# Alternating the projections, values and turned outputs between two PSUM banks

## What was changed

Keys go to bank x % 2 of `ps_m` and queries to the other bank (x being the unit they are for), value block kc to bank kc % 2, turned outputs of unit x to bank x % 2, and the output projection of unit 14 to bank 1, all others to bank 0. TensorE's waits are rewritten so that each waits for the last reader of the bank it now writes. No operation is added, left out or put at another place of its engine's program.

```diff
--- before.py
+++ after.py
@@ -188,7 +188,7 @@
             return high(blocks(x, i + NB - 1, 1)), k_lo[:, x % 3, i, :]
 
         def proj_bank(x, which):
-            return (ps_s, ps_o, ps_m)[x][:, which, :] if x < 3 else ps_m[:, 0, :]
+            return (ps_s, ps_o)[x][:, which, :] if x < 2 else ps_m[:, (x + which) % 2, :]
 
 
         def max_banks(x, t):
@@ -201,7 +201,10 @@
             return gl[:, k % RING, :] if k % CH == 0 else a32[:, k % 3, :]
 
         def wo_bank(x):
-            return ps_m[:, x == X - 1, :]
+            return ps_m[:, x == X - 2, :]
+
+        def turn_bank(x):
+            return ps_m[:, x % 2, :]
 
         def up_bank(k):
             return (ps_z if k < 2 else ps_s)[:, k % 2, :]
@@ -216,7 +219,7 @@
         def v_bank(g, kc):
             if g == 0:
                 return (ps_m if kc < 2 else ps_z)[:, kc % 2, :]
-            return ps_m[:, 1, :]
+            return ps_m[:, kc % 2, :]
 
         def adds_up(x):
             return x % 2 == 1 or x == X - 2
@@ -369,7 +372,7 @@
                 act.wait_ge(S["oT"], x + 1)
                 if x > 1:
                     act.wait_ge(S["wo"], x // 2)
-                act.activation(oT_hi[:, x % 2, :], ps_m[:, 0, :], ACT.Copy).then_inc(S["oTh_ok"], 1)
+                act.activation(oT_hi[:, x % 2, :], turn_bank(x), ACT.Copy).then_inc(S["oTh_ok"], 1)
 
             def route_exp(b):
                 act.wait_ge(S["diff_ok"], b + 1)
@@ -604,7 +607,7 @@
 
             def o_lo(x):
                 dve.wait_ge(S["oTh_ok"], x + 1)
-                nc.vector.tensor_tensor(oT_lo[:, x % 2, :], ps_m[:, 0, :], oT_hi[:, x % 2, :], ALU.subtract).then_inc(S["oTl_ok"], 1)
+                nc.vector.tensor_tensor(oT_lo[:, x % 2, :], turn_bank(x), oT_hi[:, x % 2, :], ALU.subtract).then_inc(S["oTl_ok"], 1)
 
 
             def output_bias():
@@ -898,9 +901,9 @@
                     if kc > 0:
                         ins.then_inc(S["scores"], 1)
 
-            def turn_o():
+            def turn_o(x):
                 for t in range(NB):
-                    ins = tr(ps_m[:, 0, t * P:(t + 1) * P], o_sb[:, t, :], ident[:, :])
+                    ins = tr(turn_bank(x)[:, t * P:(t + 1) * P], o_sb[:, t, :], ident[:, :])
                 ins.then_inc(S["oT"], 1)
 
             def out_proj(x):
@@ -1019,7 +1022,7 @@
                         project_v(0, 2)
                         project_v(0, 3)
                     if x == 1 and at == PE_SECOND_V:
-                        pe.wait_ge(S["qlo_ok"], 3)
+                        pe.wait_ge(S["kstep_ok"], 3)
                         project_v(1, 0)
                     if x == 0 and at in PE_FIRST_PV:
                         for n in PE_FIRST_PV[at]:
@@ -1029,38 +1032,46 @@
                     if x == LAST and at in PE_LAST_UP:
                         up(PE_LAST_UP[at])
                     if at == place["proj_k"] and x + 2 < X:
-                        if x > 1:
-                            pe.wait_ge(*((S["acc_ok"], sums(x - 2)) if adds_up(x - 2) else (S["oTl_ok"], x - 1)))
-                        if x == 0:
-                            pe.wait_ge(S["vlo_ok"], 1)
-                        if x == 1:
-                            pe.wait_ge(S["kstep_ok"], 3)
+                        pe.wait_ge(*((S["vlo_ok"], 1) if x == 0 else (S["qlo_ok"], 3) if x == 1 else (S["oTl_ok"], x - 1)))
+                        if x == PAIRS + 5:
+                            pe.wait_ge(S["diff_ok"], 1)
+                        if x == BIAS_PAIR + 1:
+                            pe.wait_ge(S["b_out_ok"], 1)
                         project(x + 2, 0)
                     if at == place["proj_q"] and x + 2 < X:
-                        pe.wait_ge(*((S["vlo_ok"], 2) if x == 0 else (S["kstep_ok"], x + 3)))
+                        if x < 2:
+                            pe.wait_ge(S["vlo_ok"], 2 + 3 * x)
+                        elif x % 2 == 1:
+                            pe.wait_ge(S["acc_ok"], sums(x - 2))
+                        elif x < 13:
+                            pe.wait_ge(S["vlo_ok"], NB + x)
+                        if x % PAIRS == 4:
+                            pe.wait_ge(S["xT_lo_ok"], 2 + x // PAIRS)
+                        if x == PAIRS + 2:
+                            pe.wait_ge(S["x1_ok"], 1)
                         project(x + 2, 1)
                     if at == place["proj_v"] and g + 1 < VG:
-                        pe.wait_ge(S["vlo_ok"], NB + x)
-                        if x == 4:
-                            pe.wait_ge(S["xT_lo_ok"], 2)
-                        if x == BIAS_PAIR + 1:
-                            pe.wait_ge(S["b_out_ok"], 1)
-                        if x == PAIRS + 2:
-                            pe.wait_ge(S["x1_ok"], 1)
+                        pe.wait_ge(S["kstep_ok"], x + 3)
                         project_v(g + 1, x % 4)
                     if at == place["turn_o"] and x > 0:
                         pe.wait_ge(S["o_ok"], x)
                         if x + 2 < X:
                             pe.wait_ge(S["qlo_ok"], x + 3)
                         else:
-                            pe.wait_ge(*((S["acc_ok"], sums(x - 2)) if adds_up(x - 2) else (S["oTl_ok"], x - 1)))
-                        turn_o()
+                            pe.wait_ge(*((S["acc_ok"], sums(x - 2)) if x == LAST else (S["kstep_ok"], X)))
+                        turn_o(x - 1)
                     if at == place["wo"] and x > 0 and adds_up(x - 1):
+                        if x < LAST:
+                            pe.wait_ge(*((S["vlo_ok"], NB + x + 1) if g + 1 < VG else (S["kstep_ok"], min(x + 3, X))))
+                        else:
+                            pe.wait_ge(S["gTl_ok"], 1)
                         out_proj(x - 1)
                     if at == place["prep"] and x in (3, PAIRS + 1, PAIRS + 3, PAIRS + 4, PAIRS + 6):
                         if x == PAIRS + 6:
                             pe.wait_ge(S["diff_ok"], 1)
-                        elif g + 1 < VG:
+                        if x % 2 == 0:
+                            pe.wait_ge(S["oTl_ok"], x)
+                        else:
                             pe.wait_ge(S["vlo_ok"], NB + x + 1)
                         if x % PAIRS == 3:
                             turn_ln(1 + x // PAIRS)
@@ -1071,7 +1082,7 @@
                         else:
                             turn_gates(0)
                     if at == place["prep"] and x == BIAS_PAIR:
-                        pe.wait_ge(S["vlo_ok"], NB + x + 1)
+                        pe.wait_ge(S["oTl_ok"], x)
                         weigh_bias()
 
             def spread_gates(k):
@@ -1101,7 +1112,7 @@
             up(3)
             pe.wait_ge(S["o_ok"], X)
             pe.wait_ge(S["acc_ok"], sums(LAST - 1))
-            turn_o()
+            turn_o(LAST)
             pe.wait_ge(S["gTl_ok"], 1)
             spread_gates(1)
             spread_gates(2)
```

## The computation

```python
n = layernorm(x)
q, k, v = (n @ W.T + b for W, b in ((Wq, bq), (Wk, bk), (Wv, bv)))   # 16 heads of 64
att = softmax(q @ k.T / 8)
x = x + (att @ v) @ Wo.T + bo
m = layernorm(x)
gate = top4(softmax(m @ router_w.T))                       # 16 experts
x = x + sum(gelu(m @ shared_up) @ shared_down) + sum(gate * gelu(m @ routed_up) @ routed_down)
```

## The kernel as it stood

| | before |
|---|---|
| median of 3 runs | 230.25 us (230.15 to 230.33) |
| the profiled execution, and the span of its slowest core | 230.43 us, 228.6 us |
| TensorE matmul busy | 217.2 us (95%) |
| VectorE busy | 183.2 us (80%) |
| GpSimd busy | 174.8 us (76%) |
| ScalarE busy | 138.5 us (61%) |
| chain that ended last | TensorE 67%, VectorE 21%, issue 6%, ScalarE 4% |
| from 34 to 60 us: TensorE, VectorE, GpSimd busy | 25.58, 24.15, 24.91 of 26.00 us |
| granted TensorE clock of the cores | 0.997 to 1.0 |

### Profiler output for the unedited kernel

One profiled execution on the slowest core, in us unless ns is written; L12 is line 12 of the kernel. 1 busy time (PEld: TensorE's weight loads), 2 busy tenths in 40 slices (PEclk: granted clock), 3 DMA queues, 4 the chain that ended last, 5 costly groups with the idle time before them and its releaser, 6 DMA issues.

```text
span 228.6 us, 6434 instructions; the slowest of 8 cores (227.9 to 228.6 us)
## 1 busy us (share of the span) xinstructions
PE 217.2 (95%) x2660; PEld 121.6 (53%) x2660; DVE 183.2 (80%) x302; ACT 138.5 (61%) x249; POOL 174.8 (76%) x175
## 2 busy tenths in 40 slices
PE   7899899999999999999999899999998999999993
PEld 2323556555665665555656555566565557444430
DVE  3488899997998798888979998888898726597464
ACT  2597776659674777575747555866464457539430
POOL 1099799998887898889899987777778863475551
PEclk9999999999999999999999999999999999999999
DMA  6992000000000000000000000000000000000011
GB/s 131 257 296 80 0 3 6 0 4 0 3 3 0 3 3 0 3 4 0 3 0 3 3 1 3 3 0 3 1 3 3 0 3 3 0 0 4 1 46 46
DMA packets 4109, 5.28 MB, mean 23 GB/s; under 512 B 624, under 2 KB 2288, under 8 KB 4080
## 3 DMA queue, kind: packets, MB, share of 16 engines
q1 hardware_dynamic: 3808, 4.74, 7.3%
q10 hardware_dynamic: 272, 0.13, 0.2%
HBM read 4.35 MB, written 0.52 MB: 21 GB/s over the span
## 4 chain that ended last, share of the span: by engine, by line
PE 67%; DVE 21%; issue 6%; ACT 4%; POOL 1%; POOLq 0%; DVEq 0%; ACTq 0%
PE ps_s L869 15%; DVE mx L586 6%; PE ps_o L861 5%; PE ps_o L862 5%; PE ps_o L863 5%; PE ps_z L835 4%; PE ps_m L795 4%; PE ps_m L799 3%; PE ps_m L796 3%; PE ps_o L951 3%; PE ps_s L877 3%; DVE o_sb L597 3%; PE ps_m L903 3%; ACT p L435 2%; DVE q_lo L574 2%
## 5 line engine op out<-in xcount | busy, mean ns | idle before, releaser
L316 POOL TENSOR_TENSOR p_lo<-p 128x512 bf16<-128x512 f32 x126 | 133.1, 1081 | 23.3 <-ACT p L435 23.2
L435 ACT ACTIVATE p<-ps_s 128x512 f32<-128x512 f32 x128 | 69.7, 596 | 55.0 <-PE ps_s L869 29.5
L586 DVE TENSOR_REDUCE mx<-ps_z 128x2 bf16<-128x1024 f32 x60 | 73.3, 1221 | 7.4 <-PE ps_z L835 7.0
L861 PE MATMUL ps_o<-vt,p 128*128 128x65 bf16 x512 | 56.2, 193 | 0.6 <-DVE o_sb L597 0.4
L861 PEld LDWEIGHTS ps_o<-vt,p 128*128 128x128 bf16 x512 | 47.6, 97 | 16.2 <-issue 4.8
L862 PE MATMUL ps_o<-vt,p 128*128 128x64 bf16 x512 | 56.2, 195 | 0.0
L863 PE MATMUL ps_o<-vt,p_lo 128*128 128x65 bf16 x512 | 55.8, 192 | 0.0
L862 PEld LDWEIGHTS ps_o<-vt,p 128*128 128x128 bf16 x512 | 47.7, 97 | 5.7
L863 PEld LDWEIGHTS ps_o<-vt,p_lo 128*128 128x128 bf16 x512 | 47.8, 99 | 0.0
L869 PE MATMUL ps_s<-q_hi,kt 64*128 64x512 bf16 x128 | 25.0, 387 | 2.4 <-ACT p L435 1.8
L869 PE MATMUL ps_s<-q_hi,k_lo 64*128 64x512 bf16 x128 | 24.3, 376 | 0.0
(11 more groups left out here) (171 smaller groups left out, 377.8 us busy)
## 6 DMA issues: line engine op xcount, KB each, us to landing
w<-w SPq DMA_DIRECT2D x12, 256.0 KB, 7.9
x1T<-yT SPq DMA_DIRECT2D x1, 512.0 KB, 8.3
outT<-o_st SPq DMA_DIRECT2D x4, 128.0 KB, 1.8
y_tok<-y SPq DMA_DIRECT2D x1, 256.0 KB, 9.4
y_tok<-y ACTq DMA_DIRECT2D x1, 128.0 KB, 2.8
y_tok<-y SPq DMA_DIRECT2D x1, 128.0 KB, 3.4
w<-w SPq DMA_DIRECT2D x1, 128.0 KB, 7.0
b_col<-b_cols SPq DMA_DIRECT2D x1, 12.5 KB, 5.7
```

The lines of the kernel that those rows point to most:

```text
L316: nc.gpsimd.tensor_tensor(p_lo[:, h, kc, :], p32[:, h, kc, :], p_hi(h, kc), ALU.subtract).then_inc(S["plo_ok"], 1)
L435: act.activation(p32[:, h, kc, :], ps_s[:, s % 2, :], ACT.Exp, scale=SCALE).then_inc(S["exp_ok"], 1)
L586: nc.vector.tensor_reduce(mx[:, x % 2, :, t], max_banks(x, t)[:, :, :], AX.X, ALU.max).then_inc(S["max_ok"], 1)
L861: mm(d, ph, vh, start=(kc == 0 and t == 0), stop=False, skip_group_check=True)
```

## A guess before measuring

The prediction took TensorE's in-order stream to bound most of the kernel, VectorE setting the pace around units 1 and 2. 1.8 us added and 1.0 removed gave +0.8 on 230.25, so 231.1 us, range 229.7 to 232.1.

## Measured

Slower: a run takes 1.1% more time than it did.

| | before | changed |
|---|---|---|
| median | 230.26 us (230.15 to 230.33, 4 runs) | 232.87 us (232.71 to 233.00, 4 runs) |
| ratio | | 1.0113 (95% interval 1.0102 to 1.0125) |
| spans of the eight cores | 227.9 to 228.6 us | 228.7 to 231.2 us |
| TensorE, VectorE busy on the slowest core | 217.2, 183.2 us | 218.8, 184.1 us |

What follows compares the result with a forecast made beforehand.

Steps and rivals of the forecast that it cites:

- That the wait would arise, and where: Unit 1: query projection waits until VectorE has subtracted the second group's values, starting near 32.95 instead of 31.00, about 1.9 us later.
- That only the stall's own 1.8 us is passed on: Unit 1: VectorE's reciprocal of the outputs waits for products behind the late projection; about 1.8 us passed on, nothing taking it back.
- The stall sized at 1.8 us: Unit 1: the query projection's new wait for the value subtraction adds 1.8 us to the kernel time.
- The gain of 1.0 us from the dropped wait for the key steps: Query projections no longer wait for VectorE to read the keys; excess about 1.1 us, 1.0 removed in the sum.
- The reading of the 0.4 us: Of 6.7 us put down to 13 key waits, 0.43 us each also precedes operations waiting for nothing, so only excess counts.
- The other new waits given nothing: Waits for value, output and sum reads mostly follow in VectorE's order from waits already there; given no time.
- the risk that the key projection of unit 13 waits for two small router operations: Unit 13: key projection now waits for two small router operations; a smaller risk on the slow side, no size given.

## Looking back

### Why the prediction was right and wrong

The prediction was 231.1 us (229.7 to 232.1), slower; the time was 232.87 us, above that range. The direction and the place were right, the size was not.

**The main cause of the measured outcome** is one new wait. In unit 1 the change puts a value block and the query projection behind it into one bank of `ps_m`, and VectorE reads the value block only behind a row maximum of the scores issued just ahead. TensorE stood idle for 1.92 us there on every core. In the profiled execution the granted clock of four of the eight cores then fell from 2.4 to 1.2 GHz for some 3.5 us (by the mean clocks, three to five cores in the other executions). That wait alone, put into the kernel before, took it from 230.38 to 234.17 us; the changed kernel with this wait taken out took 229.06 us, 1.3 us less than before, and so it did with only VectorE's subtraction moved ahead of the maximum.

**That the wait would arise, and where: right.** The start was forecast at 32.95 us; it was 32.97 on the core that had been profiled before (core 3) and 32.94 on the slowest. VectorE's reciprocal of the outputs, the next link of the chain, moved from 32.85 to 34.56, by 1.7 us, where about 1.8 was forecast.

**That only the stall's own 1.8 us is passed on: this is the step that failed.** The prediction took the work behind the stall to run as fast as before, and its sum has no term for TensorE's clock. It did not run as fast: in the windows of the slowest core the granted clock is 0.50 from 34.4 to 36.0 us and 0.56 from 36 to 38, where before it was 1.00 from 34 to 60. With the same stall but 16 matmuls of zeros in the gap, no core fell and the kernel took 231.27 us, so the clock costs 1.6 us of the 232.87. That is the missing term. Without it the time is within 0.2 us of the forecast of 231.1, and that in part by luck: the stall was put 0.4 us too low and the gain 0.3 us too low, and the two nearly cancel. The page "TensorE: Matmul & The Clock Gate" of the Trainium skill says in its section "What's actually happening" that a clock gate lets the array run at 1.2 or 2.4 GHz according to how busy it has been. By that rule idle TensorE time can cost more than its length, and the traces of four cores agree; the other four had the same 1.92 us of idle time and kept 2.4 GHz, and no run here shows why.

**The stall sized at 1.8 us: 0.4 too low.** With the stall at full clock (the gap filled with zeros) and without it, the changed kernel took 231.27 and 229.06 us, a difference of 2.2. About 1.7 is the late reciprocal; some 0.5 was lost in unit 2, where the next two reciprocals are 11.96 us apart on core 3 against 11.44 before. What changed there is told in the last section.

**The gain of 1.0 us from the dropped wait for the key steps: 1.3, but only some 0.8 of it from that wait.** The prediction's own working gave about 1.1 us, and its sum took 1.0. The reading of the 0.4 us that stands before every such load as no wait was right: it is still there in the changed kernel, put down to "issue". Of the 1.3 us, 0.6 lie in unit 10, where the matmul had stood idle for 0.7, and 0.2 in unit 2, where the weight load had stood idle for 0.63 us and now does for 0.43. Another 0.4 come right behind unit 10, where the following unit runs 11.38 us instead of 11.76. No wait of TensorE was dropped there; one short operation of VectorE took 0.33 us instead of 0.71, the same 0.4 us. The prediction had no step for it, and the last section tells of it.

**The other new waits given nothing, and the risk that the key projection of unit 13 waits for two small router operations: right.** Around that projection the reciprocals are 11.64 us apart, against 11.65 before, and in the changed kernel without the stall no wait of TensorE's matmuls for another engine is longer than in the kernel before.

The sum as measured: -1.3 (the gains elsewhere), +2.2 (the stall), +1.6 (the clock), together +2.5 of the 2.6 us. The forecast had -1.0, +1.8 and nothing for the clock.

### What to carry to other kernels

A change that frees banks everywhere is decided at its worst place: for each rewritten wait, look for the reader's place in its own engine's program, and for what that reader waits for itself. Here a wait that looked harmless closed a loop: TensorE issued scores, VectorE took their maximum, and only then read the bank that TensorE wanted next. A gap of 1.92 us on TensorE with matmuls behind it cost 3.8 us here, so price such a gap at more than its length, look at the clock of every core and not only the slowest, and try first whether moving the one reader ahead removes it: here that turned a loss of 1.1% into a gain of 0.5%.

### What the runs showed of the hardware

**The clock falls after a gap of 1.92 us, on some cores.** In the profiled execution of the changed kernel all eight cores had the same gap at the same place of the program, its end between 31.9 and 33.0 us of each core's time; on four of them the clock then fell to 0.50 for some 3.5 us. The fall came 0.5 to 1.4 us after the gap had ended, with TensorE busy again (an estimate from windows of 0.5 us: on core 6 the projection started at 32.16 and the clock stood at 0.66 from 32.5 to 33.0; on core 0 at 32.94, and at 0.83 from 34.0 to 34.5). In the kernel before with this gap alone, one core had fallen already when the projection started: its first matmul took 0.61 us where the seven others took 0.39. By the mean clocks it was not the same cores from one execution to the next. With the gap filled by matmuls of zeros none fell. What decides between cores is not shown by these runs.

**A tiny VectorE operation ended with GpSimd's.** In units 2 and 10 VectorE adds a constant to 4 columns, right behind the reciprocal. That operation in unit 2 and GpSimd's operation around it, in the changed kernel on core 3:

```profile
45.00 0.90 DVE L512 TENSOR_SCALAR ln<-ln 128x4 f32<-128x4 f32 x1
```
```profile
44.83 1.04 POOL L319 TENSOR_TENSOR p_lo<-p 128x512 bf16<-128x512 f32 x1
```

It ended at 45.90, GpSimd's at 45.87. Before, it began at 43.31 and took 0.31 us, and GpSimd's operation ended near 43.6. On one core of each kernel it took 0.31 us (before), 0.43 (subtraction ahead), 0.51 (stall taken out), 0.73 (the kernel before with the new wait) and 0.90 us (stall filled, and the change), and the time between the two reciprocals around it grew with it: 11.44, 11.48, 11.57, 11.78, 11.95 and 11.96 us. So the stall seems to have cost its last 0.5 us by moving VectorE's short operation to the start of a GpSimd one.

In unit 10 the same thing went the other way. The operation and GpSimd's in the kernel before, on core 3:

```profile
133.01 0.71 DVE L509 TENSOR_SCALAR ln<-ln 128x4 f32<-128x4 f32 x1
```
```profile
132.66 1.03 POOL L316 TENSOR_TENSOR p_lo<-p 128x512 bf16<-128x512 f32 x1
```

They ended at 133.72 and 133.69. With the new wait alone it took 0.72 us there, and in all four kernels with moved banks 0.33 us; in these it began some 0.7 us behind the start of GpSimd's operation, where before it began 0.35 us behind it, and the interval behind went from 11.76 to 11.38 us. That is the 0.4 us of the gain that no dropped wait explains. In neither unit was this cause tried alone. The page "SBUF — State Buffer" of the Trainium skill, section "SBUF: two separate sides", says that VectorE's operations in a two-port mode and GpSimd's take one pair of ports as an exclusive lock for a whole instruction; the ends of the two operations agree with that. Whether this operation ran in such a mode no run here shows.
